# Differential attention in a decoder layer: in each half of a slot the scores by query and their masks stand in front of the scores by key

## The chip, the cores and the metric

One core of a Trainium2 chip runs the whole layer as one program. The metric is the device time of one execution in microseconds (us), as the median of several executions. A profile, taken on one execution, gives every instruction's start and duration on the engines: TensorE (PE, with its weight loads shown apart as PEld), VectorE (DVE), ScalarE (ACT), GpSimd (POOL) and SyncE (SP), which here issues transfers.

## What is computed

A decoder layer over 16 batches of 256 tokens of width 512, in float32: differential self-attention, cross-attention and a mixture of experts, each with a layer norm ahead of it and a residual. The change touches the first of the three:

```python
q1, q2 = split(x @ wq.T); k1, k2 = split(x @ wk.T); v = x @ wv.T    # 32 query heads, 8 groups, width 16
q1, k1, q2, k2 = rope(...)
a1 = softmax(q1 @ k1.T * scale + causal)
a2 = softmax(q2 @ k2.T * scale + causal)
attn = (a1 - lam_full * a2) @ v * (1 - LAMBDA_INIT)
x = x + attn @ wo.T
```

## The kernel before, in words

Differential attention runs first, for some 1,200 us; then come cross-attention and the experts. Its unit is half a batch: 16 of the 32 heads, with both branches (`br` 0 and 1) side by side on rows 0 to 63 and 64 to 127 of TensorE. A half `j` is cut into six slots `q` = 0 to 5, and every engine's program is a list of such slots, written out by hand in a `step(j, q)` of its own. There is no scheduler: each engine runs its list in order and waits on semaphores.

Scores are made twice. The scores by query (`query_scores`, line 851, into the PSUM banks `d_m`) stand with queries on the partitions and serve only to find each row's maximum, which VectorE takes (lines 670 and 676). The scores by key (`key_scores`, line 814, into the two banks `d_e`) come a slot or more later, with keys on the partitions and the negated maxima in two added rows; ScalarE raises them (line 548) into `d_probs`, which `weigh_values` (line 883) multiplies with the values into `d_o`. Causal masks are added by small matmuls: `query_masks` (line 864) where the scores cover the first tokens, `key_masks` (line 828) on the diagonal blocks.

In TensorE's slot there are two halves, `g2` = 0 and 1. Each makes a pair of key score matmuls (one for each branch) and a set of query scores (four matmuls, or eight and four masks, called short and long below). Between the halves stand, in the slots that have them, a turn of the weighted values that ScalarE copied out in the slot before (`turn_values`, `d_o_sb`), the turn of the negated maxima (`turn_max`, `d_nm`, in slot 3) and a projection of 12 matmuls (line 782). Behind the second half come `weigh_values`, the turn of projected heads (`turn_item`, `d_tok`), and turns of rows (`d_attn`, `d_x_sb`).

Three waits order the slot. Key scores wait until ScalarE has emptied both `d_e` banks, that is for the exponentials of the pair before (`key_banks`); query scores wait until VectorE has read the `d_m` banks that they write, three banks in a ring that projections share; and turns wait for their input and for one of two banks `d_t`. ScalarE's slot is: the exponentials of the first pair, the high part of projected heads (`d_tok`, line 516), those of the second pair, the copy of maxima (line 540, slot 3), the copy of weighted values (line 557, in slots 0, 1, 3 and 5), copies of turned heads (line 533), and the high part of turned rows (line 506). GpSimd takes the low part of the heads (line 464).

Two halves make one batch: the even half `j` carries the output projection of an earlier batch in slots 4 and 5 and query projections in slots 1 and 2; the odd half carries the key projections (slots 1 and 2) and two query projections (slots 3 and 4). Slots 0 of both halves, slot 3 of the even and slot 5 of the odd half have no projection.

Of the kernel before, what the change touches and what calls it, by code (L numbers as in the profile page):

```python
# [141 lines left out]
def differential_attention(nc, ctx, memory, x, w_qkv, w_o, lambdas, rope, ident, causal, x1, weights, w_exp, x_sorted, prepared):  # L142
# [99 lines left out]
    def live(h):  # L242

        return 0 <= h < H

    def quad_after(j, q):

        g = QS * j + q + 1
        return g if 0 <= g < QS * H else None

    def scores_in(j, q):

        h, first = (j + 1, BEAT * (q + QS // 2)) if q < QS // 2 else (j + 2, BEAT * (q - QS // 2))
        return [(h, k) for k in range(first, first + BEAT)] if live(h) else []

    def item_in(j, q):

        h = j + AHEAD
        i = {1: 4, 2: 5}.get(q) if h % 2 else {1: 0, 2: 1, 3: 2, 4: 3}.get(q)
        return (h // 2, i) if live(h) and i is not None else None  # L260

    def slot_before(j, q):
        return (j, q - 1) if q else (j - 1, QS - 1)
# [6 lines left out]
    def batch_out(j):  # L270

        return j // 2 - 1 if j % 2 == 0 and j >= 2 else None
# [9 lines left out]
    def turn_in(j, q):  # L282

        h, k = (j - 1, 3) if q == 0 else (j, TURNS.get(q))
        return 4 * h + k if live(h) and k is not None else None
# [461 lines left out]
    def tensor(pe):  # L747
# [23 lines left out]
        def evacuated(which, n):  # L771
            for k in range(2):
                slot, u = PLACE[which, n, k]
                pe.wait_ge(t_free[slot], u + 2)

        def project(name, w_hi, w_lo, lo, n, t):

            slot, u = PLACE[name]
            pe.wait_ge(m_free[slot], u + 1)
            parts = [(a, w, c) for a, w in ((tr_hi, w_hi), (tr_hi, w_lo), (tr_lo, w_hi)) for c in range(DC)]  # L780
            for k, (a, w, c) in enumerate(parts):
                ins = mm(m_ps[slot][:, 0:n], a[:, c, t * P:t * P + P], w[:, c, lo:lo + n],
                         start=(k == 0), stop=(k == len(parts) - 1))
            ins.then_inc(m_full[slot], 1)

        def project_heads(n, i):
            what, t = ITEMS[i]
            lo, width = (2 * D, 384) if what == "k" else (what * 512, 512)
            if i in (0, 2, 4):
                evacuated("x", n)  # L790
            project(("proj", n, i), wq_hi, wq_lo, lo, width, t)
# [8 lines left out]
        def key_banks(g, g2):  # L800

            h, q = divmod(g, QS)
            if q == 0 and g2 == 0:
                pe.wait_ge(nm_placed, h * 32 + 33)
            for br in range(2):
                pe.wait_ge(e_free[br], 2 * g + g2 + 1)
# [27 lines left out]
        def query_scores(h, k):  # L834

            half, par, s = h % 2, h // 2 % 2, h % SLOTS
            gi, r = divmod(k, 3)
            if k == 0:
                pe.wait_ge(q_stacked[s], (h // SLOTS + 1) * 128)
                if half == 0:  # L840
                    pe.wait_ge(k_stacked[par], (h // 4 + 1) * 128 + 32)
            banks_ = [PLACE["score", h, k, br] for br in range(2)]
            for slot, u in banks_:
                pe.wait_ge(m_free[slot], u + 1)
            t, first, count = (0, REP * gi, REP) if r == 0 else (1, REP * gi + 2 * (r - 1), 2)
            n = P * (t + 1)
            for a in range(count):
                for br in range(2):
                    lo, hi = 64 * br, 64 * br + ROWS
                    slot = banks_[br][0]  # L850
                    ins = mm(m_ps[slot][:, a * n:a * n + n], q_st[lo:hi, s, first + a, t * P:t * P + P],  # L851
                             k_st[lo:hi, par, half * HALF_G + gi, 0:n], start=(a == 0), stop=(t == 1), skip_group_check=True)
                    if t == 1 and a == count - 1:
                        ins.then_inc(m_full[slot], 1)

        def query_masks(h, k):

            if k % 3:
                return
            for turn in range(2):  # L860
                for br in range(2):
                    slot, _ = PLACE["score", h, k, br]
                    lo, at = 64 * br, 64 * (br ^ turn)
                    ins = mm(m_ps[slot][:].rearrange("p (a k) -> p a k", a=REP)[:, :, at:at + 64], mask_t[lo:lo + 64, turn, :],
                             idb[lo:lo + 64, lo:lo + 64].unsqueeze(1).to_broadcast([64, REP, 64]),
                             start=False, stop=(turn == 1), skip_group_check=True)
                    if turn == 1:
                        ins.then_inc(m_full[slot], 1)
# [20 lines left out]
        def turn_values(i):  # L889

            pe.wait_ge(o_free, i + 2)
            transposes(("turn", i), [o_sb[:, i % 2, r * P:r * P + P] for r in range(REP)])

        def turn_max(h):
            pe.wait_ge(nm_ready, h + 1)
            transposes(("max", h), [nm[:].rearrange("p b a n -> p (b a n)")])

        def step(j, q):
            b, g, scores = batch_out(j), quad_after(j, q), scores_in(j, q)
            for g2 in range(2):  # L900
                if g2 and turn_in(j, q) is not None:
                    turn_values(turn_in(j, q))
                if g2 and q == 3 and live(j + 1):
                    turn_max(j + 1)
                if g2 and item_in(j, q):
                    project_heads(*item_in(j, q))
                if g2 and q in (4, 5) and b is not None:
                    if q == 4:
                        evacuated("attn", b)
                    project(("out", b, q - 4), wo_hi, wo_lo, 0, D, q - 4)  # L910
                if g is not None:
                    key_banks(g, g2)
                    key_scores(g, g2)
                    key_masks(g)
                if scores:
                    query_scores(*scores[g2])
                    query_masks(*scores[g2])
            if live(j):
                weigh_values(QS * j + q)
            if item_in(*slot_before(j, q)):  # L920
                turn_item(*item_in(*slot_before(j, q)))
            if rows_turned(j, q):
                n, k = rows_turned(j, q)
                pe.wait_ge(xn_ready, n * NT + NT)
                transposed_rows("x", n, k, x_sb)
            if values_turned(j, q):
                pe.wait_ge(attn_ready, 8 * b + 8)
                transposed_rows("attn", *values_turned(j, q), attn[:, b % 2, :, :])
# [1500 lines left out]
```

## Time and profile before

| | |
|---|---|
| median of 3 runs | 3205.55 us (3205.02 to 3212.35) |
| the profiled execution: its own time, and its span | 3204.99 us, 3203.2 us |
| busy share of the span: PE, PEld, DVE, ACT, POOL | 94%, 66%, 67%, 51%, 23% |
| granted TensorE clock over the span | 0.975 |

The span runs from the first to the last instruction on the engines; what the time has beyond it lies around the program. The busy share is an average over the whole layer. A wait of TensorE is idle time of the engine that carries the highest share.

### The profile page before, as it was taken

To read this page: it belongs to the slowest core of one execution; us is meant where nothing else is said; L and a number is where in the kernel's file an instruction comes from. 1 tells how busy PE (TensorE), PEld (TensorE's weight loads), DVE (VectorE), ACT (ScalarE), POOL (GpSimd) and SP (SyncE) were. 2 spreads that over 40 slices of the span, in tenths; PEclk is the share of its full clock that TensorE was granted. 3 is DMA by queue.
4 is the path that set the end of the run, shared out by engine and by line. 5 is a ranking of instruction groups with operands and counts; after the bars stand their busy time and mean duration, and the time that the engine had idled before them with its cause. 6 is when DMAs were issued, how large, how long until landed. Compare 5 with 4: busy or idle time off the path is not lost. (4 is left out here: it accounts for less than half of the span.)

```text
span 3203.2 us, 54060 instructions
## 1 busy us (share of the span) xinstructions
PE 3016.5 (94%) x19362; PEld 2112.7 (66%) x19362; DVE 2136.6 (67%) x4977; ACT 1625.7 (51%) x2781; POOL 734.2 (23%) x852
## 2 busy tenths in 40 slices
PE   4899999999999988999999977999999999999999
PEld 3566666666666654444444436888999999888887
DVE  3777777777777775788888835444666666555543
ACT  2455555555555554466666643333666666433332
POOL 2222222222222221344444321630000000111100
PEclk8999999999999997899999988999999999999999
DMA  4444445544455334577777626973666666766532
GB/s 107 92 91 95 95 99 106 109 91 96 98 106 109 68 79 121 152 212 217 222 205 221 177 96 236 328 260 122 245 246 239 238 240 237 281 224 222 194 128 78
DMA packets 283686, 527.16 MB, mean 165 GB/s; under 512 B 35086, under 2 KB 158734, under 8 KB 278302
## 3 DMA queue, kind: packets, MB, share of 16 engines
q1 hardware_dynamic: 259246, 377.01, 42.6%
q0 software_dynamic: 24176, 146.69, 13.0%
q8 instruction: 159, 2.61, 0.3%
q14 instruction: 105, 0.86, 0.1%
HBM read 294.82 MB, written 130.55 MB: 133 GB/s over the span
## 5 line engine op out<-in xcount | busy, mean ns | idle before, releaser
L548 ACT ACTIVATE d_probs<-d_e 128x512 f32<-128x512 f32 x768 | 417.3, 596 | 418.8 <-PE d_e L828 277.1
L2099 DVE TENSOR_TENSOR f_w_lo<-f_raw,f_w_hi 128x1536 fp32r<-128x1536 f32 (+1 forms) x205 | 350.1, 1708 | 269.4 <-ACT f_w_hi L2045 269.3
L676 DVE CUSTOM_DVE_ANT_0 d_m<-d_m,d_mask_w 128x256 f32<-128x256 f32 x1024 | 403.0, 456 | 71.7 <-PE d_m L851 70.4
L1288 ACT ACTIVATE c_probs<-d_e 128x512 f32<-128x512 f32 x512 | 281.4, 607 | 206.3 <-PE d_e L1477 205.9
L1377 DVE TENSOR_REDUCE c_mx<-d_m 128x1 f32<-128x512 f32 x512 | 320.5, 674 | 79.6 <-PE d_m L1467 79.3
L2292 PE MATMUL f_bank<-f_xh,f_w_hi 128*128 128x512 f32 (+2 forms) x1640 | 342.0, 331 | 22.5 <-DVE f_w_lo L2099 20.9
L2045 ACT CAST f_w_hi<-f_raw 128x1536 fp32r<-128x1536 f32 (+1 forms) x205 | 295.4, 1441 | 123.6 <-PE f_bank L2310 112.6
L2292 PE MATMUL f_bank<-f_xl,f_w_hi 128*128 128x512 f32 (+2 forms) x1640 | 338.7, 329 | 0.0
L2292 PE MATMUL f_bank<-f_xh,f_w_lo 128*128 128x512 f32 (+2 forms) x1640 | 338.7, 329 | 0.0
L2292 PEld LDWEIGHTS f_bank<-f_xh,f_w_hi 128*128 128x128 f32 (+1 forms) x1640 | 263.6, 184 | 56.8 <-issue 22.9
L2292 PEld LDWEIGHTS f_bank<-f_xh,f_w_lo 128*128 128x128 f32 (+1 forms) x1640 | 259.0, 185 | 27.8
L2292 PEld LDWEIGHTS f_bank<-f_xl,f_w_hi 128*128 128x128 f32 (+1 forms) x1640 | 259.0, 185 | 27.7
L2074 ACT CAST f_h_hi<-f_h 128x512 fp32r<-128x512 f32 (+2 forms) x205 | 102.2, 499 | 333.3 <-DVE f_h L2248 333.3
L1477 PE MATMUL d_e<-c_q_st,c_k_st 98*128 98x512 f32 x512 | 220.1, 433 | 13.7 <-ACT c_probs L1288 9.5
L2310 PE MATMUL f_bank<-f_w_hi,f_h_hi 128*128 128x512 f32 (+1 forms) x586 | 229.5, 392 | 1.6 <-DVE f_acc L2122 1.6
L2310 PE MATMUL f_bank<-f_w_lo,f_h_hi 128*128 128x512 f32 (+1 forms) x586 | 229.2, 391 | 0.0
L814 PE MATMUL d_e<-d_q_st,d_k_st 50*128 50x512 f32 x768 | 195.2, 502 | 35.6 <-ACT d_probs L548 32.3
L2310 PE MATMUL f_bank<-f_w_hi,f_h_lo 128*128 128x512 f32 (+1 forms) x586 | 228.2, 389 | 0.0
L1467 PE MATMUL d_m<-c_k_st,c_q_st 96*128 96x512 f32 x512 | 219.8, 437 | 1.6 <-DVE c_mx L1377 1.6
L851 PE MATMUL d_m<-d_k_st,d_q_st 48*128 48x128 f32 (+1 forms) x2048 | 205.0, 297 | 17.1 <-DVE d_mx L676 9.2
L883 PE MATMUL d_o<-d_probs,d_v_sb 128*32 128x512 f32 x1536 | 214.8, 633 | 0.0
L2071 ACT ACTIVATE f_act_g<-f_bank 128x512 f32<-128x512 f32 (+2 forms) x205 | 98.1, 479 | 207.9 <-PE f_bank L2292 207.9
(198 smaller groups left out, 5136.4 us busy)
## 6 DMA issues: line engine op xcount, KB each, us to landing
f_raw<-weights_in SPq DMA_DIRECT2D x88, 768.0 KB, 5.2
d_q_st<-d_q_tr SPq DMA_DIRECT2D x128, 256.0 KB, 5.4
x_sorted_scratch<-d_mask_w SPq DMA_DIRECT2D x78, 256.0 KB, 4.5
f_rows_in<-x_sorted_scratch SPq DMA_DIRECT2D x78, 256.0 KB, 3.0
y_sorted_scratch<-f_acc SPq DMA_DIRECT2D x78, 256.0 KB, 2.5
d_x_sb<-x_in SPq DMA_DIRECT2D x64, 256.0 KB, 4.4
d_q_st<-d_q_tr SPq DMA_DIRECT2D x128, 128.0 KB, 5.0
c_k_st<-c_kh SPq DMA_DIRECT2D x128, 128.0 KB, 3.1
```

Of the source, the lines that this page charges most:

```text
L548: a.activation(probs[:, g % PSLOTS, gi, :], e_ps[e % 2][:], ACT.Exp, scale=HD ** -0.5).then_inc(e_free[e % 2], 1)
L676: ins = v.tensor_tensor_reduce(half, half, mask_w[:], 1.0, LOWEST, ALU.add, ALU.max, mx[:, h % 2, br, first + a, t:t + 1])
L851: ins = mm(m_ps[slot][:, a * n:a * n + n], q_st[lo:hi, s, first + a, t * P:t * P + P], k_st[lo:hi, par, half * HALF_G + gi, 0:n], start=(a ...
L883: ins = mm(o_ps[to:to + 32, :], v_sb[:, h // 2 % SLOTS, kt, h % 2 * HALF_G + 2 * gp + g2, :], probs[:, g % PSLOTS, 2 * g2 + br, :], start= ...
L1288: a.activation(probs[g % PSLOTS][:, j, :], e_ps[e % 2][:], ACT.Exp, scale=XROWS ** -0.5).then_inc(e_free[e % 2], 1)
L1377: v.tensor_reduce(mx[:, n % 2, i:i + 1], m_ps[s][:], AX_X, ALU.max).then_inc(m_free[s], 1)
L1467: mm(m_ps[s][:], q_st[n % 3][0:96, h, c * P:c * P + P], k_st[n % 3][0:96, h, :], start=True, stop=True).then_inc(m_full[s], 1)
L1477: mm(e_ps[e % 2][:], k_st[n % 3][0:98, 4 * t + j, c * P:c * P + P], q_st[n % 3][0:98, 4 * t + j, :], start=True, stop=True).then_inc(e_ful ...
L2045: a.copy(w_of(w_hi, u), raw_of(u)).then_inc(w_hi_done, 1)
L2099: v.tensor_tensor(w_of(w_lo, u), raw_of(u), w_of(w_hi, u).bitcast(F32), ALU.subtract).then_inc(w_lo_done, 1)
L2292: ins = mm(dst, w[:, col:col + u.width], x[:, at % 2, c, 0:u.tokens], start=(m == 0), stop=(m == len(parts) - 1))
L2310: ins = mm(y_of(u.kind, u.n, t)[:], part[0:u.width, s, t * P:t * P + P], w[0:u.width, at:at + D], start=(u.first and m == 0), stop=(u.last ...
```

## The change

In `tensor(pe)`, in `step`, the two blocks at the end of each half change places. No instruction is added, removed or resized, and the lists of the other four engines are the same. The banks that each matmul writes are the same too.

```diff
@@ in step(j, q) of tensor(pe), inside "for g2 in range(2)" @@
                     project(("out", b, q - 4), wo_hi, wo_lo, 0, D, q - 4)
+                if scores:
+                    query_scores(*scores[g2])
+                    query_masks(*scores[g2])
                 if g is not None:
                     key_banks(g, g2)
                     key_scores(g, g2)
                     key_masks(g)
-                if scores:
-                    query_scores(*scores[g2])
-                    query_masks(*scores[g2])
             if live(j):
                 weigh_values(QS * j + q)
```

On TensorE, from slot 5 of an odd half to the first key pair of slot 1 of the even half behind it, the program of before reads (L814 key scores, L828 their masks, L851 query scores, L864 their masks, L883 weighted values, L765 turns):

```order
 L814 MATMUL d_e<-d_q_st,d_k_st 128x512 x2
 L828 MATMUL d_e<-d_idb,d_mask 128x4x64 x4
 L851 MATMUL d_m<-d_k_st,d_q_st 128x256 x4
 L814 MATMUL d_e<-d_q_st,d_k_st 128x512 x2
 L828 MATMUL d_e<-d_idb,d_mask 128x4x64 x4
 L851 MATMUL d_m<-d_k_st,d_q_st 128x256 x4
 L883 MATMUL d_o<-d_probs,d_v_sb 32x512 x4
 L765 MATMUL d_t<-d_idf,d_tok 128x128 x8
 L814 MATMUL d_e<-d_q_st,d_k_st 128x512 x2
 L828 MATMUL d_e<-d_idb,d_mask 128x4x64 x4
 L851 MATMUL d_m<-d_k_st,d_q_st 128x128 x8
 L864 MATMUL d_m<-d_idb,d_mask_t 128x4x64 x4
```

Behind these rows stands the turn of `d_o_sb`, and then the slot's second half. The changed program has in the same place:

```order
 L851 MATMUL d_m<-d_k_st,d_q_st 128x256 x4
 L814 MATMUL d_e<-d_q_st,d_k_st 128x512 x2
 L828 MATMUL d_e<-d_idb,d_mask 128x4x64 x4
 L851 MATMUL d_m<-d_k_st,d_q_st 128x256 x4
 L814 MATMUL d_e<-d_q_st,d_k_st 128x512 x2
 L828 MATMUL d_e<-d_idb,d_mask 128x4x64 x4
 L883 MATMUL d_o<-d_probs,d_v_sb 32x512 x4
 L765 MATMUL d_t<-d_idf,d_tok 128x128 x8
 L851 MATMUL d_m<-d_k_st,d_q_st 128x128 x8
 L864 MATMUL d_m<-d_idb,d_mask_t 128x4x64 x4
 L814 MATMUL d_e<-d_q_st,d_k_st 128x512 x2
 L828 MATMUL d_e<-d_idb,d_mask 128x4x64 x4
```

In slot 0 the long set of query scores now stands ahead of the first key pair, and between the two key pairs stand the turn and the short set, where the long set and the turn stood.

In slot 3 of an even half, on TensorE, before (L765 of `d_nm` is the turn of the maxima, of `d_tok` that of heads, of `d_attn` that of rows):

```order
 L814 MATMUL d_e<-d_q_st,d_k_st 128x512 x2
 L851 MATMUL d_m<-d_k_st,d_q_st 128x128 x8
 L864 MATMUL d_m<-d_idb,d_mask_t 128x4x64 x4
 L765 MATMUL d_t<-d_idf,d_nm 128x128
 L814 MATMUL d_e<-d_q_st,d_k_st 128x512 x2
 L851 MATMUL d_m<-d_k_st,d_q_st 128x256 x4
 L883 MATMUL d_o<-d_probs,d_v_sb 32x512 x4
 L765 MATMUL d_t<-d_idf,d_tok 128x128 x8
 L765 MATMUL d_t<-d_idf,d_attn 128x128 x4
```

and in the changed program:

```order
 L851 MATMUL d_m<-d_k_st,d_q_st 128x128 x8
 L864 MATMUL d_m<-d_idb,d_mask_t 128x4x64 x4
 L814 MATMUL d_e<-d_q_st,d_k_st 128x512 x2
 L765 MATMUL d_t<-d_idf,d_nm 128x128
 L851 MATMUL d_m<-d_k_st,d_q_st 128x256 x4
 L814 MATMUL d_e<-d_q_st,d_k_st 128x512 x2
 L883 MATMUL d_o<-d_probs,d_v_sb 32x512 x4
 L765 MATMUL d_t<-d_idf,d_tok 128x128 x8
 L765 MATMUL d_t<-d_idf,d_attn 128x128 x4
```

The short set of query scores moved from behind the second key pair to the place right behind the turn of the maxima.

## Rows read from the trace of the kernel before

**Rows 1.** Busy time by stretch: us; engines' busy us; PEclk, DMA share, GB/s.

```profile
646.00:650.00 4.00, 4.00 (x22) 2.11 (x14) 1.48 (x8) 2.49 (x6) 0.35 (x1) 0.57 0.25 73
766.60:841.34 74.74, 71.32 (x555) 45.49 (x554) 57.61 (x204) 41.16 (x79) 17.80 (x22) 0.98 0.46 98
841.34:914.50 73.16, 69.75 (x555) 44.87 (x554) 57.62 (x204) 41.15 (x79) 17.84 (x22) 1.00 0.46 100
```

**Rows 2.** Waits of PE, 841 to 988 us: total us, times, longest.

```profile
PE d_e L814 <- ACT d_probs L548: 2.9, 4, 1.1
PE d_t L765 <- DVE d_nm L689: 1.5, 2, 0.8
```

**Rows 3.** Timeline of PE, odd slot 5 to even slot 1: start, duration, [wait].

```profile
693.44 0.50 PE L814 MATMUL d_e<-d_q_st,d_k_st 50*128 50x512 f32 x2
...
695.50 0.50 PE L814 MATMUL d_e<-d_q_st,d_k_st 50*128 50x512 f32 x2 [1.09 <-ACT d_probs L548]
...
696.41 1.07 PE L883 MATMUL d_o<-d_probs,d_v_sb 128*32 128x512 f32 x8
697.41 1.09 PE L765 MATMUL d_t<-d_idf,d_tok 128*128 128x128 f32 x8
698.43 0.50 PE L814 MATMUL d_e<-d_q_st,d_k_st 50*128 50x512 f32 x2
...
699.73 0.66 PE L765 MATMUL d_t<-d_idf,d_o_sb 128*128 128x128 f32 x4
700.76 0.50 PE L814 MATMUL d_e<-d_q_st,d_k_st 50*128 50x512 f32 x2 [0.38 <-ACT d_probs L548]
...
702.80 0.49 PE L814 MATMUL d_e<-d_q_st,d_k_st 50*128 50x512 f32 x2
...
703.46 0.66 PE L765 MATMUL d_t<-d_idf,d_o_sb 128*128 128x128 f32 x4
```

**Rows 4.** Timeline of ACT, even slots 0 and 1.

```profile
701.57 1.09 ACT L548 ACTIVATE d_probs<-d_e 128x512 f32<-128x512 f32 x2 [0.94 <-PE d_e L828]
702.80 0.59 ACT L557 COPY d_o_sb<-d_o 128x512 f32<-128x512 f32 x1
703.36 1.09 ACT L548 ACTIVATE d_probs<-d_e 128x512 f32<-128x512 f32 x2
```

**Rows 5.** Timeline of PE, the tail: key scores without query scores behind them.

```profile
1240.41 0.50 PE L814 MATMUL d_e<-d_q_st,d_k_st 50*128 50x512 f32 x2
...
1241.07 1.06 PE L883 MATMUL d_o<-d_probs,d_v_sb 128*32 128x512 f32 x8
```

**Rows 6.** Timeline of POOL, odd slot 5.

```profile
695.95 1.29 POOL L464 TENSOR_TENSOR d_tok<-d_rot_c,d_tok 128x512 f32<-128x512 f32 x1 [3.01 <-ACT d_tok L516]
```

**Rows 7.** Timeline of PE, even slot 3.

```profile
718.91 0.33 PE L765 MATMUL d_t<-d_idf,d_nm 128*128 128x128 f32 x1 [0.75 <-DVE d_nm L689]
719.16 0.50 PE L814 MATMUL d_e<-d_q_st,d_k_st 50*128 50x512 f32 x2
719.60 0.50 PE L851 MATMUL d_m<-d_k_st,d_q_st 48*128 48x256 f32 x4
720.03 1.06 PE L883 MATMUL d_o<-d_probs,d_v_sb 128*32 128x512 f32 x8
...
722.50 0.63 PE L765 MATMUL d_t<-d_idf,d_attn 128*128 128x128 f32 x4 [0.39 <-ACT d_q_tr L533]
```

**Rows 8.** Timeline of DVE, even slot 3.

```profile
717.80 0.69 DVE L633 TENSOR_TENSOR d_tr_lo<-d_t,d_tr_hi 128x512 fp32r<-128x512 f32 x1 [1.71 <-ACT d_tr_hi L506]
...
718.77 1.28 DVE L670 TENSOR_REDUCE d_mx<-d_m 128x4 f32<-128x512 f32 x2
```

**Rows 9.** Timeline of ACT, even slot 3.

```profile
721.16 0.59 ACT L557 COPY d_o_sb<-d_o 128x512 f32<-128x512 f32 x1 [0.16 <-PE d_o L883]
721.77 1.07 ACT L533 CAST d_q_tr<-d_t 128x512 fp32r<-128x512 f32 x2
```

**Rows 10.** Timeline of PE, odd slots 0 and 1.

```profile
663.07 0.50 PE L814 MATMUL d_e<-d_q_st,d_k_st 50*128 50x512 f32 x2
...
665.13 0.49 PE L814 MATMUL d_e<-d_q_st,d_k_st 50*128 50x512 f32 x2
...
669.18 0.93 PE L782 MATMUL d_m<-d_wq_hi,d_tr_hi 128*128 128x384 f32 x4 [0.24 <-DVE d_tr_lo L633]
```

## Prediction

> **What bounds the kernel now.** I read the busy time by stretch first, over one batch of differential attention at a time, since the change touches that stage alone. A batch takes 73.16 us, of which TensorE is busy 69.75; VectorE has 57.62 and ScalarE 41.15 [rows 1]. So TensorE sets the pace, and what it waits is what the order of its list can win or lose. The table of waits says for what: in two batches 2.9 us, in four waits, for ScalarE's exponentials in front of key scores, and 1.5 us for the negated maxima in front of their turn [rows 2]. The timelines then show where these waits lie: nearly all in slots without a projection. In odd slot 5 the second key pair waits 1.09 us, in the even slot 0 behind it 0.38 [rows 3]; in even slot 3 the turn of the maxima waits 0.75 and a turn of rows 0.39 [rows 7]. Elsewhere a projection of some 3 us stands between the two halves and covers nearly everything. The neighbouring batch shows one thing more: it took 74.74 us with the same instruction counts, and its granted clock was 0.98 instead of 1.00 [rows 1].
>
> **The change, part by part.** Nothing is added, so the cost of the matmuls themselves is asked first, then each place where TensorE waits.
>
> *The matmuls.* A masked key pair with a short query set behind it takes 0.91 us up to the weighted values (695.50 to 696.41) [rows 3]. A masked key pair alone takes 0.66 (1240.41 to 1241.07) [rows 5]. So a short set costs 0.25 when it shares the stretch with a key pair, and a long one 0.64 (698.43 to 699.73 is 1.30, less 0.66) [rows 3]. Both operations split the array into two row halves, and a half of a slot keeps one run of them between two full-array operations, as before. I therefore cost the swap by itself at nothing. The trace has no query set directly ahead of a key pair, so the far end is a set that shares nothing with the pair behind it. The nearest row is the short set behind an unmasked pair, 0.43 up to the weighted values (719.60 to 720.03) [rows 7]; 0.43 less 0.25 is 0.18, in 360 halves 65 us. The other end is nothing too, since a set that already shares the whole stretch has no more to share. The Trainium skill, TensorEngine Tiling (Array Packing), section Key Properties, says that changing the tiling mode drains TensorE. By that rule the swap costs nothing, since the number of changes stays; the trace has no row on a query set ahead of keys to agree or not.
>
> *The floor between two key pairs.* After a masked pair starts, its exponentials start 0.81 us later (700.76 to 701.57), run 1.09, and the next pair starts 0.14 after their end (702.66 to 702.80) [rows 3, 4]: together 2.04, and the 2.06 from 693.44 to 695.50 is that floor. Before, a first query set, then the turn, lay between the two pairs; now the turn and the second set do. Before, the second set lay outside this stretch, and now the first set does. Where the first is the long one and the second short (slots 0 and 3), 0.39 us less cover is left.
>
> *Odd slot 5.* Both sets are short. The first key pair starts 0.25 later, and so does the second (695.75), but behind it only 0.66 remains, so the weighted values start at 696.41 as before. Yet ScalarE's cast of the heads stands behind the first exponentials, and GpSimd behind that: its 695.95 plus 1.29 ends at 697.24, just ahead of the turn at 697.41 [rows 3, 6]. Shifted by 0.25 it ends at 697.49, so the turn starts near 697.6: 0.2 late.
>
> *Even slots 0 and 1.* The turn ends at 698.62, the long set at 699.26, and there the first key pair starts. The second can start 2.06 later, at 701.32, against 700.76. Its exponentials start at 702.13 and end at 703.22; then ScalarE copies the weighted values in 0.59, to 703.83 [rows 4], and the turn in slot 1, which stood at 703.46, 0.07 after that copy's end, can start at 703.90. Before, a query set lay between the key pair and this turn and covered the copy; now the turn follows the key pair at once. Loss up to here: **0.44 us**, the 0.2 of slot 5 included. A projection follows and takes no part of it back, because nothing on TensorE is idle there.
>
> *Even slot 2, odd slot 2.* The same turn waits for the same copy, but the key pair before it has no mask, and its exponentials start 0.56 after it (702.80 to 703.36) [rows 3, 4], 0.25 sooner. I take **0.1 us each**, between 0 and 0.44.
>
> *Even slot 3.* The turn of the maxima hangs on VectorE's split of the rows turned before (717.80, released by ScalarE), not on the query scores [rows 8]; its 0.75 stays. Behind it the second query set now comes at once, at 719.16, but its bank is read by the first of the two reduces that start at 718.77 and take 1.28 together; it is free near 719.45, and the set starts near 719.55, as it does now (719.60) [rows 7, 8]. The second key pair follows at 719.80 in place of 719.16. Everything that ScalarE does from there is 0.64 late: exponentials, maxima, weighted values (which lose their 0.16 of waiting), turned heads; and the turn of rows at 722.50 waits for these [rows 7, 9]. 0.64 less 0.16 gives **0.5 us**, between 0.2 (what the weighted values are late) and 0.64.
>
> *Odd slots 0 and 1.* The two key pairs stand 2.06 apart now, without a wait [rows 10]. The long set moves the first to 663.71, the floor puts the second at 665.77, the weighted values at 666.43, against 665.13 plus 0.91: 0.39 late. The projection of slot 1 (669.18) already waits for VectorE's split, which follows ScalarE's [rows 10], so all of this shows: **0.4 us**.
>
> *Sum.* 0.44 + 0.1 + 0.5 + 0.4 + 0.1 = 1.54 us a batch. Key and query scores meet in the slots of 30 of the 32 halves, 15 batches: 23 us. The bounds are 0 and 0.44 + 0.44 + 0.64 + 0.4 + 0.44 = 2.36 us, or 35.
>
> *The clock.* At 646 to 650 us, right behind even slot 3, the granted clock is 0.57 [rows 1], most of it at the lower level, 1.2 GHz; the batch with such a fall takes 1.58 us longer (74.74 against 73.16). There are three such falls in the 15 batches (at 424, 646 and 792 us; one row stands for them), all behind the waits of even slot 3. The change makes these waits longer: 0.75 and 0.39 [rows 7] are 1.14, and 0.5 comes to it. I estimate 8 falls in place of 3: 5 x 1.58 = 8 us, between 0 and 12 x 1.58 = 19.
>
> Against the profiled execution's 3204.99 us, which stands 0.6 below the median of the runs: 3205 + 23 + 8 = **3236 us**.
>
> **Rivals.** *The slack takes it.* Waits that come later on ScalarE shrink as TensorE comes later, and what I add is only moved. For it: odd slot 5 shows such a balance. Against it: behind each loss stands a projection with TensorE busy throughout. Time: within 0.3% of now, 3205.
>
> *Faster: the query scores fill the waits for exponentials.* If the first set in front of a key pair gave ScalarE the time that the pair now waits for, the 1.47 us a batch in odd slot 5 and even slot 0 would go: 15 x 1.47 = 22, so 3183. It decides from 10 / 15 = 0.7 us a batch, and if TensorE waited in front of first pairs. Against it: both waits stand in front of second pairs [rows 3], and there one set is put in as one is taken out.
>
> *The clock falls much oftener, or the swap costs on the array.* Falls in every batch at both places where waits grow, behind even slot 3 and odd slot 0, are 30 less 3, 27 x 1.58 = 43 us, with the 23 some 3271. A set that shares half as little as the far end above costs 32 us, which with 23 gives 3260, and the far end 3293. For it: the falls of now already stand where waits cluster. The Trainium skill, TensorE: Matmul & The Clock Gate, section A second HAM failure mode, describes short idles between groups of matmuls that make the clock fall and rise over and over; by it the time would be this rival's. The trace agrees so far as three falls in 15 batches go.
>
> **How the numbers follow.** About 0.3%, or 10 us, is what a measurement of this kernel tells from no change. My forecast (3215 to 3258) has 0.60, the balance 0.22, the faster case 0.09, the last 0.09. Slower is 0.60 + 0.09 = 0.69. The range leaves out most of the faster case and half of the last: 3198 to 3264; the forecast's own range is 3215 to 3258.
>
> **What would show it.** Right: a batch of about 74.7 us at full clock; a wait of some 0.5 in front of the second key pair in slot 0 of both halves (0.38 and none now); turns of weighted values that wait for ScalarE's copy in slots 1 and 2; in even slot 3 a wait of query scores for VectorE; more windows at the lower clock. Wrong: key pairs that no longer wait in odd slot 5, query sets in front of key pairs that take more than 0.25 and 0.64, or falls of the clock at other places.

## The result, and the profile after

| | before | after |
|---|---|---|
| median of 6 runs, us | 3208.16 (3205.02 to 3214.38) | 3242.16 (3225.26 to 3245.78) |
| ratio, with 95% interval | | 1.0099 [1.0086, 1.0111] |
| profiled execution (span), us | 3204.99 (3203.2) | 3234.89 (3233.1) |
| its mean granted clock | 0.975 | 0.974 |

The changed kernel is slower by 34 us. The forecast was 3236, in a range of 3198 to 3264. Busy time by stretch gives a place to the 29.9 us between the two profiled executions. The first fence is the kernel before: the start up to the same point of a batch, 13 steady batches, and the end of the stage. The columns are those of [rows 1].

```profile
101.10:204.10 103.00, 93.83 (x757) 60.84 (x757) 81.36 (x294) 57.23 (x109) 27.73 (x31) 1.00 0.46 95
204.10:1159.40 955.30, 911.32 (x7202) 585.13 (x7202) 748.62 (x2653) 535.04 (x1015) 231.66 (x286) 0.99 0.46 97
1159.40:1281.70 122.30, 101.31 (x639) 51.81 (x640) 74.26 (x228) 58.09 (x106) 18.34 (x23) 0.83 0.42 106
```

The second is the changed kernel: the same three stretches, then one batch at full clock and one place where the clock fell.

```profile
102.30:214.00 111.70, 101.39 (x757) 63.42 (x757) 78.31 (x294) 56.24 (x108) 27.49 (x31) 0.94 0.43 88
214.00:1195.60 981.60, 930.50 (x7202) 580.46 (x7202) 718.32 (x2653) 527.88 (x1015) 229.74 (x286) 0.99 0.44 94
1195.60:1312.90 117.30, 100.12 (x639) 51.04 (x640) 72.14 (x230) 58.35 (x107) 18.34 (x23) 0.84 0.45 111
743.71:818.69 74.98, 70.97 (x555) 44.32 (x555) 55.26 (x205) 40.53 (x79) 17.69 (x22) 1.00 0.45 97
288.00:298.00 10.00, 8.88 (x47) 5.26 (x46) 5.30 (x19) 6.25 (x12) 1.28 (x1) 0.66 0.12 34
```

The counts of the steady stretch are equal (7202 matmuls in both), so only waits, the overlap of neighbouring matmuls and the clock can differ. The 13 batches give 26.3 us, the start 8.7 (its clock went from 1.00 to 0.94), and the end gives 5.0 back. The start's part is not shown to be the change's: e_keys_short and f_mixed below, whose order is that of before or nearly so, have a fall of the clock there too (from 114 us). Where a batch of before took 73.16 us [rows 1], one of after takes 74.98. TensorE is idle for 4.01 us of it in place of 3.41, and busy for 70.97 in place of 69.75 with the same matmuls. So only 0.6 us of the loss shows as waits; the timeline below shows what the rest is.

The waits of TensorE in two batches of the changed kernel, 773.34 to 923.30 us, answer to [rows 2] (total, times, longest):

```profile
PE d_e L814 <- ACT d_probs L548: 1.6, 4, 0.6
...
PE d_t L765 <- DVE d_nm L689: 1.5, 2, 0.8
PE d_m L851 <- DVE d_mx L670: 1.3, 4, 0.4
PE d_m L851 <- DVE d_mx L676: 1.2, 2, 0.6
```

Key scores wait less for ScalarE's exponentials, 1.6 in place of 2.9. In return the query scores (L851) now wait 2.5 us for VectorE's maxima; two batches of before had no such wait [rows 2].

To see where the batch grew, I cut it at the start of each slot's weighted values. A stretch has the name of the slot whose weighted values end it: "even 0" runs from those of odd slot 5 to those of even slot 0.

| stretch, us | odd 0 | 1 | 2 | 3 | 4 | 5 | even 0 | 1 | 2 | 3 | 4 | 5 | sum |
|---|---|---|---|---|---|---|---|---|---|---|---|---|---|
| before | 4.54 | 6.49 | 5.50 | 6.31 | 7.12 | 4.98 | 5.26 | 6.18 | 6.15 | 6.04 | 8.83 | 5.75 | 73.15 |
| after | 4.94 | 6.48 | 5.64 | 6.33 | 7.26 | 4.98 | 5.77 | 6.21 | 6.29 | 6.28 | 8.86 | 5.90 | 74.94 |

(74.95 by unrounded starts.) The loss is 1.80 us a batch, half of it in slot 0 of the two halves (0.40 and 0.51).

The timeline of TensorE from odd slot 5 to even slot 1 of the changed kernel answers to [rows 3]:

```profile
717.89 0.39 PE L814 MATMUL d_e<-d_q_st,d_k_st 50*128 50x512 f32 x2
...
719.11 0.50 PE L851 MATMUL d_m<-d_k_st,d_q_st 48*128 48x256 f32 x4 [0.59 <-DVE d_mx L676]
719.84 0.50 PE L814 MATMUL d_e<-d_q_st,d_k_st 50*128 50x512 f32 x2 [0.23 <-ACT d_probs L548]
...
720.51 1.07 PE L883 MATMUL d_o<-d_probs,d_v_sb 128*32 128x512 f32 x8
721.62 1.09 PE L765 MATMUL d_t<-d_idf,d_tok 128*128 128x128 f32 x8
722.65 0.66 PE L851 MATMUL d_m<-d_k_st,d_q_st 48*128 48x128 f32 x8
...
723.30 0.48 PE L814 MATMUL d_e<-d_q_st,d_k_st 50*128 50x512 f32 x2
...
723.95 0.66 PE L765 MATMUL d_t<-d_idf,d_o_sb 128*128 128x128 f32 x4
724.53 0.51 PE L851 MATMUL d_m<-d_k_st,d_q_st 48*128 48x256 f32 x4
725.62 0.50 PE L814 MATMUL d_e<-d_q_st,d_k_st 50*128 50x512 f32 x2 [0.58 <-ACT d_probs L548]
...
726.28 1.07 PE L883 MATMUL d_o<-d_probs,d_v_sb 128*32 128x512 f32 x8
...
727.64 0.50 PE L814 MATMUL d_e<-d_q_st,d_k_st 50*128 50x512 f32 x2
728.08 0.65 PE L765 MATMUL d_t<-d_idf,d_o_sb 128*128 128x128 f32 x4
```

Read two distances here. In even slot 0 the two key pairs stand 2.32 us apart (723.30 to 725.62), and they stood 2.33 apart before (698.43 to 700.76 [rows 3]): this is a floor. Ahead of the first pair there now stands the long query set, so the pair starts 1.68 behind the turn of the tokens, where it was 1.02; behind the second pair the short set is gone, 0.66 to the weighted values in place of 0.91. In odd slot 5 the wait of 1.09 has become two: 0.59 in which the second query set waits for VectorE, and 0.23 for ScalarE.

The rows also show how waiting time turns into busy time. Where nothing holds them, a set directly ahead of a pair costs what it did behind it: the long set and the pair take 1.30 together (722.65 to 723.95), as before (698.43 to 699.73 [rows 3]). But the second pair waits 0.58 behind the short set, and then they share nothing: the set takes its 0.51, and the pair 0.66 up to the weighted values, where the two took 0.91 before (700.76 to 701.67).

ScalarE in even slots 0 and 1 of the changed kernel, to be held against [rows 4]:

```profile
724.38 1.08 ACT L548 ACTIVATE d_probs<-d_e 128x512 f32<-128x512 f32 x2 [0.94 <-PE d_e L828]
726.41 1.08 ACT L548 ACTIVATE d_probs<-d_e 128x512 f32<-128x512 f32 x2 [0.94 <-PE d_e L828]
727.41 0.58 ACT L557 COPY d_o_sb<-d_o 128x512 f32<-128x512 f32 x1
```

The exponentials of the first pair start 1.08 behind it (723.30 to 724.38), those of the second 0.79 (725.62 to 726.41). That is the 0.3 by which the floor of even slot 0 is longer than the 2.04 from its second pair to the next one before (700.76 to 702.80 [rows 3]). The delay lies neither in the pair nor in work that ScalarE has: the first pair's masks end at 724.01, the second's at 726.35, so the exponentials start 0.37 behind them in the one case and 0.06 in the other, and ScalarE has been idle since 723.44 (its casts at 722.37 take 1.07). What holds it there is open.

Even slot 3 of the changed kernel, TensorE, for [rows 7]:

```profile
743.71 0.33 PE L765 MATMUL d_t<-d_idf,d_nm 128*128 128x128 f32 x1 [0.75 <-DVE d_nm L689]
744.40 0.50 PE L851 MATMUL d_m<-d_k_st,d_q_st 48*128 48x256 f32 x4 [0.36 <-DVE d_mx L670]
744.71 0.42 PE L814 MATMUL d_e<-d_q_st,d_k_st 50*128 50x512 f32 x2
745.06 1.06 PE L883 MATMUL d_o<-d_probs,d_v_sb 128*32 128x512 f32 x8
746.08 1.09 PE L765 MATMUL d_t<-d_idf,d_tok 128*128 128x128 f32 x8
747.58 0.63 PE L765 MATMUL d_t<-d_idf,d_attn 128*128 128x128 f32 x4 [0.41 <-ACT d_q_tr L533]
748.13 0.51 PE L851 MATMUL d_m<-d_k_st,d_q_st 48*128 48x256 f32 x4
...
749.04 0.66 PE L765 MATMUL d_t<-d_idf,d_o_sb 128*128 128x128 f32 x4
```

The last two rows are of slot 4: a short set and a masked pair behind it, without a wait, take 0.91 (748.13 to 749.04), what the pair and the set took before in the other order [rows 3].

And ScalarE there, for [rows 9]:

```profile
745.21 1.08 ACT L548 ACTIVATE d_probs<-d_e 128x512 f32<-128x512 f32 x2 [0.56 <-PE d_e L814]
...
746.32 0.62 ACT L557 COPY d_o_sb<-d_o 128x512 f32<-128x512 f32 x1
746.82 1.10 ACT L533 CAST d_q_tr<-d_t 128x512 fp32r<-128x512 f32 x2
```

The new wait of 0.36 stands where it was forecast, behind the turn of the maxima. The weighted values start 1.35 behind that turn (743.71 to 745.06), 1.12 before [rows 7].

### The profile page after: what moved, and what is told of

Same layout as the page of the kernel before. It is cut to its first block and busy times, and to the rows that moved or that the text cites. A ratio compares the mean times of both kernels' runs of the same rounds, so it can differ in the third digit from the quotient of the medians.

```text
span 3233.1 us, 54060 instructions
## 1 busy us (share of the span) xinstructions
PE 3037.9 (94%) x19362; PEld 2108.4 (65%) x19362; DVE 2100.2 (65%) x4977; ACT 1617.6 (50%) x2781; POOL 728.1 (23%) x852
## 5 line engine op out<-in xcount | busy, mean ns | idle before, releaser
L851 PEld LDWEIGHTS d_m<-d_k_st,d_q_st 48*128 48x128 f32 x2048 | 151.0, 192 | 176.2 <-issue 144.4
L851 PE MATMUL d_m<-d_k_st,d_q_st 48*128 48x128 f32 (+1 forms) x2048 | 220.8, 314 | 40.5 <-DVE d_mx L676 19.7
L883 PE MATMUL d_o<-d_probs,d_v_sb 128*32 128x512 f32 x1536 | 213.6, 629 | 0.0
```

The lines of the kernel that those rows point to most:

```text
L883: ins = mm(o_ps[to:to + 32, :], v_sb[:, h // 2 % SLOTS, kt, h % 2 * HALF_G + 2 * gp + g2, :], probs[:, g % PSLOTS, 2 * g2 + br, :], start= ...
```

## The experiments

My theory was that of the prediction: ScalarE sets a floor between the two key pairs of a slot (the least distance at which they can start), and what stands outside that stretch is added to it. Its first rival was that a batch simply pays for each half in which the query set comes first (by the array, or by a later key pair), so that the parts of the change add up. A second was that the order of the matmuls itself costs time on the array. In every kernel only the condition `first`, or one operation, is changed. A batch is read at full clock; "falls" are the places between 140 and 1180 us of the one profile where the granted clock, read in steps of 2 us, is below 1.

| kernel | median, us (runs) | ratio to before | batch, us | falls |
|---|---|---|---|---|
| before | 3207.9 to 3210.5 | | 73.15 | 3 |
| after | 3242.16 (6) | 1.0099 [1.0086, 1.0111] | 74.95 | 4 |
| a_slot0 | 3224.79 (6) | 1.0049 [1.0032, 1.0067] | 74.23 | 1 |
| b_not0 | 3226.07 (6) | 1.0047 [1.0028, 1.0065] | 74.26 | 7 |
| c_first | 3241.63 (6) | 1.01 [1.0083, 1.0116] | 75.18 | 8 |
| d_second | 3240.48 (6) | 1.0096 [1.008, 1.0112] | 74.93 | 6 |
| e_keys_short | 3183.17 (5) | 0.992 [0.9906, 0.9933] | 72.36 | 5 |
| e_queries_short | 3206.87 (11) | 0.9997 [0.9988, 1.0006] | 73.10 | 9 |
| f_mixed | 3214.68 (11) | 1.0016 [1.0007, 1.0025] | 73.25 | 6 |
| g_keys_fill | 3204.56 (12) | 0.9987 [0.9976, 0.9998] | 73.14 | 0 |
| h_queries_fill | 3224.25 (6) | 1.0046 [1.0031, 1.0062] | 75.04 | 0 |
| i_keys_both | 3155.14 (5) | 0.9832 [0.9814, 0.9849] | 71.73 | 1 |
| j_queries_both | 3162.69 (5) | 0.9858 [0.9841, 0.9876] | 72.03 | 4 |

**Which slots pay.** The query scores come first in slot 0 alone (a), or in all slots but 0 (b).

```diff
+                first = q == 0        # b_not0: q != 0
+                if scores and first:
+                    query_scores(*scores[g2])
+                    query_masks(*scores[g2])
                 if g is not None:
...
-                if scores:
+                if scores and not first:
```

> The query scores stand first in slot 0 of every half only; the other slots are as before. Theory (a floor between two key pairs: the exponentials of one pair must end before the next pair starts; a swap costs where the other work between two pairs is less than the floor): 0.41 us in odd slot 0 and 0.50 in even slot 0, as in the trace of the changed kernel, and about 0.3 in even slot 1, where no query set is left between the second pair of slot 0 and the first of slot 1. 1.2 us a batch, 15 batches: 18 us slower, +0.56%. Rival 1 (the swap costs the same in each half of a slot, by the array or by issue): 2 of 12 slots of 1.82 us, 0.30 us a batch, 5 us, +0.14%. Rival 2 (mostly the clock): slower by whole falls of 1.6 us, in the granted clock and not in batches at full clock.

> The query scores stand first in all slots but 0. Theory: 0.15 us each in slot 2 of both halves, odd slot 4 and even slot 5, 0.23 in even slot 3, and some 0.1 back in even slot 1: 0.73 us a batch, 11 us slower, +0.34%. Rival 1 (the same cost in each half): 10 of 12 slots of 1.82 us, 1.52 us a batch, 23 us, +0.7%.

In a the batch grows by 1.08 us, in b by 1.11. Two of twelve slots alone cost more than half of what the whole change does; an equal share for each half would have put 0.30 there. The two parts together make 2.19, more than the 1.80 of the whole. In b the size was missed (0.73 expected). Odd slot 4 and even slot 5 lose what was expected (7.28 and 5.91); but even slot 0, whose order is that of before, takes 5.38 and not 5.26, and even slot 1 does not win the 0.1.

**Which half pays.** The query scores come first in the first half of each slot alone (c), or in the second alone (d).

```diff
+                first = g2 == 0       # d_second: g2 == 1
```

> Only the first half of each slot has its query scores first, so that only the turn is left between the two key pairs of a slot without a projection. Theory (floor): even slots 5 to 1 0.78 us a batch, odd slot 0 0.64, even slot 3 0.28, odd slot 4 0.14: 1.84 us a batch, 28 us slower, +0.86%: as much as the whole change, with half of the moves. Rival 1 (each half bears its part): half of the whole change, 14 us, +0.43%.

> Only the second half of each slot has its query scores first, so that both query sets stand between the key pairs of a slot, and none between the second pair of a slot and the first of the next. Theory (floor): nothing lost in slots 0 and 5; 0.38 us in each of four places where weighted values alone stand between the pairs (into even slots 1 and 2, odd slot 2 and even slot 5; the one into even slot 1 is paid for by slot 0), 0.23 in even slot 3: 1.4 us a batch, 20 us slower, +0.63%; with the run with only the first halves it adds up to 48 us, much more than the whole change. Rival 1: half of the whole change, 14 us, +0.43%, and the two together give the whole change, 27 us.

Each alone costs about as much as both: 2.03 and 1.78 us a batch, 1.80 for the whole. The ratios add up to 1.96% where the change has 0.99%. So the parts do not add up, and the first rival falls. The waits of one batch say why. First c_first (826.4 to 901.61):

```profile
PE d_e L814 <- ACT d_probs L548: 3.3, 4, 1.3
```

then d_second (588.33 to 663.25):

```profile
PE d_e L814 <- ACT d_probs L548: 1.3, 4, 0.3
PE d_m L851 <- DVE d_mx L676: 1.1, 1, 1.1
PE d_m L851 <- DVE d_mx L670: 0.9, 3, 0.4
```

In c both sets lie outside the stretch between the two key pairs, at most a turn or a projection covers the exponentials, and TensorE waits 3.3 us for ScalarE, where two batches of before have 2.9 [rows 2]. In d both lie inside, in odd slot 5 one directly behind the other, and the second waits until VectorE has read banks (2.0 us a batch). These are two different engines. The prediction had the wait for VectorE in even slot 3 alone, and for the other slots ScalarE's floor.

**Take the first floor away.** In both orders the exponentials of the weighted scores are computed on 128 of 512 columns (which part is left out stands in the expectations).

```diff
-                a.activation(probs[:, g % PSLOTS, gi, :], e_ps[e % 2][:], ACT.Exp, scale=HD ** -0.5)...
+                n = 512 if g < PSLOTS else 128
+                a.activation(probs[:, g % PSLOTS, gi, 0:n], e_ps[e % 2][:, 0:n], ACT.Exp, scale=HD ** -0.5)...
```

> The order of before. From the third quad on, the exponentials are taken of 128 of the 512 columns only, and the factors of the attention are zero, so that the attention adds nothing: a kernel that leaves work out, to shorten ScalarE's part of the floor between key pairs. Theory (floor): the two waits in front of second key pairs, 1.47 us a batch, go for the most part: 15 to 21 us faster than before, -0.5 to -0.65%. Rival (exponentials are not what TensorE waits for): no change.

> The order of the change, with the same short exponentials and zero factors as the run e_keys_short. Theory (floor): of 1.82 us a batch the parts that hang on VectorE's reading of the banks stay (even slot 3 0.23, odd slot 4 0.15, odd slots 0 and 5 some 0.2 each), 0.8 us a batch, so that the difference to e_keys_short is about 12 us, less than half of the 27 us between the two orders with full exponentials. Rival 1 (cost in each half, on the array): the difference stays at 27 us. Rival 3 (VectorE's banks alone make the difference): it stays at 27 us too, and the trace shows it as waits for lines 670 and 676.

The two batches now differ by 0.74 us (73.10 less 72.36) and not by 1.80, so ScalarE's floor made more than half of the loss. What is left stands mostly in front of query scores. A row of e_queries_short in odd slot 0, whose stretch takes 4.69 and not 4.37 (its lines are one higher):

```profile
525.65 0.50 PE L852 MATMUL d_m<-d_k_st,d_q_st 48*128 48x256 f32 x4 [0.27 <-DVE d_mx L671]
```

Not each slot goes that way: even slot 1 takes 6.51 in e_keys_short and 6.16 in e_queries_short, so 0.74 is what is left on balance. The times differ by more, 23.7 us, the profiled executions by 20.9: 13 batches give 16.4 of these (9.6 at full clock, the rest with 4 more falls), and the start 4.7.

**Use it.** If ScalarE's floor were all, it should pay to put more query sets under it where TensorE waited in before: in even slot 0 one on either side of the turn, and one ahead of the first key pair of even slot 1.

```diff
+                first = j % 2 == 0 and (q, g2) in ((0, 1), (1, 0))
```

> The query scores stand first only in the second half of even slot 0 and in the first half of even slot 1, the places where by the theory they cost nothing and cover something: in slot 0 both sets then lie between the key pairs. Theory: the weighted values of slot 0 start 0.25 us sooner and the turn of slot 1 0.15 to 0.25 sooner: 2 to 4 us faster than before, -0.1%, at the edge of what can be measured; no slower than before in any case. Rival 1 (cost in each half): 2 of 24 halves of 1.82 us, 0.15 us a batch, 2 us slower.

It did not: 1.0016, and a batch of 73.25 us, not under 73.15. TensorE in even slots 0 and 1 of f_mixed:

```profile
706.16 0.50 PE L851 MATMUL d_m<-d_k_st,d_q_st 48*128 48x256 f32 x4 [0.29 <-DVE d_mx L670]
...
708.36 0.50 PE L851 MATMUL d_m<-d_k_st,d_q_st 48*128 48x256 f32 x4 [0.20 <-DVE d_mx L676]
```

The wait for exponentials is gone from there, and the second query sets wait for VectorE. With this my theory needed its second half: two floors of nearly equal length lie over each other, and moving a set from one only uncovers the other.

**Take both floors away.** As e, and VectorE's maxima too read a quarter of each row.

```diff
-                                        m_ps[slot][:].rearrange("p (a k) -> p a k", a=count),
+                                        m_ps[slot][:].rearrange("p (a k) -> p a k", a=count)[:, :, 0:32],
-                        ins = v.tensor_tensor_reduce(half, half, mask_w[:], 1.0, LOWEST, ALU.add, ALU.max,
+                        ins = v.tensor_tensor_reduce(half[:, 0:64], half[:, 0:64], mask_w[:, 0:64], 1.0, LOWEST, ALU.add, ALU.max,
```

> As e_keys_short (the order of before, exponentials of 128 of 512 columns, attention factors zero), and VectorE takes its maxima of a quarter of the columns only (32 of 128, 64 of 256), with the exponentials' scale zero so that all stays finite: both that TensorE waits for in front of a second half are short. It leaves most of the softmax out. For the comparison with j_queries_both; alone some 0.8 to 1.5 us a batch faster than before, at 72 us a batch.

> The order of the change, with the same cuts as i_keys_both. Theory (two floors of nearly the same length, ScalarE's exponentials and VectorE's reading of the banks, and nothing on the array): with both cut the orders differ by 0.2 us a batch or less at full clock, 3 us, where they differed by 0.74 with short exponentials and by 1.80 with none cut. Rival (a cost of the order on the array, query scores ahead of key scores): 0.7 us a batch stays.

The batches differ by 0.29 us (72.03 less 71.73, unrounded starts), the times by 7.6. Of 1.80 us 1.06 went with ScalarE's work and 0.45 with VectorE's. What is left is nearly all in one place, the stretch of even slot 0 (5.13 against 4.80), and TensorE's rows of j_queries_both there, with one of ScalarE, say what it is:

```profile
539.87 0.48 PE L815 MATMUL d_e<-d_q_st,d_k_st 50*128 50x512 f32 x2
...
541.11 0.50 PE L852 MATMUL d_m<-d_k_st,d_q_st 48*128 48x256 f32 x4
541.55 0.49 PE L815 MATMUL d_e<-d_q_st,d_k_st 50*128 50x512 f32 x2
540.96 0.45 ACT L549 ACTIVATE d_probs<-d_e 128x128 f32<-128x128 f32 x2 [0.94 <-PE d_e L829]
```

ScalarE's floor is short there, but not gone. The exponentials start 1.09 behind the first pair, take 0.45, and the second pair starts 0.14 after them, 1.68 behind the first. So it stands 0.44 behind its set, where 0.34 would do (717.55 to 717.89 in after), and shares less with it: set and pair take 1.10 up to the weighted values at 542.21, and pair and set 0.90 in i_keys_both (539.07 to 539.97). The other 0.12 is the turn of the tokens, 1.11 behind odd slot 5's weighted values and 0.99 in i: it starts at 538.20, just after GpSimd's low part ends (536.86 and 1.28 make 538.14). Nothing is left for a price of the order on the array, which the 0.91 and 1.30 in both orders show more directly. The Trainium skill, TensorEngine Tiling (Array Packing), section Key Properties, says that changing the tiling mode drains TensorE; as the order leaves the number of changes as it was, this agrees, though no run here shows the drain itself.

**Keep the clock up.** In both orders five transposes of the identity fill the wait ahead of the turn of the maxima, into the bank that the turn then overwrites.

```diff
+            if h % 2:
+                slot, u = PLACE["max", h]
+                pe.wait_ge(t_free[slot], u + 1)
+                for _ in range(5):
+                    nc.tensor.transpose(t_ps[slot][:, 0:P], idf[:], idf[:])
             pe.wait_ge(nm_ready, h + 1)
```

> The order of before, with five more transposes of the identity (128 x 128) in even slot 3, into the bank that the turn of the maxima writes behind them, so that TensorE works in the 0.75 us in which it waited there. Theory (the clock falls because of the waits around even slot 3): no falls, or one, in place of 3 in a profile; 2 to 5 us faster than before; batches at full clock stay at 73.15 us. Rival (falls come by the time of day of the clock gate, whatever the waits): 3 falls or more, no change.

> The order of the change with the same five transposes in even slot 3. Theory: batches at full clock stay at 74.95 us, and the falls behind even slot 3 go or become fewer; 15 x 1.80 = 27 us slower than before is left of some 32, with the falls of before gone too 22 to 27, +0.7 to +0.85%. Rival: as the change, +1.0%.

Even slot 3 of h_queries_fill shows the filler (L899), the turn without its wait, and the wait of query scores left as it was:

```profile
585.10 0.77 PE L899 MATMUL d_t<-d_idf 128*128 128x128 f32 x5
585.93 0.33 PE L765 MATMUL d_t<-d_idf,d_nm 128*128 128x128 f32 x1
586.62 0.51 PE L851 MATMUL d_m<-d_k_st,d_q_st 48*128 48x256 f32 x4 [0.36 <-DVE d_mx L670]
```

One of its batches, then the stretch of time that stood for 13 batches of after (in h it is no whole number of them):

```profile
585.93:660.97 75.04, 71.70 (x560) 44.89 (x560) 55.27 (x205) 40.56 (x79) 17.75 (x22) 1.00 0.45 97
214.00:1195.60 981.60, 937.64 (x7306) 587.31 (x7306) 721.80 (x2665) 529.80 (x1020) 230.98 (x287) 1.00 0.44 94
```

The batch is not shorter (75.04 against 74.95), and yet the run takes 3224 us and not 3242: no fall is left between 140 and 1180 us. One profile with few falls proves little (a_slot0 and i_keys_both have one), but the six times agree: 3222 to 3228 us, where the changed kernel has 3225 to 3246. So some 18 us of the changed kernel's time were the clock's. The order of before wins perhaps 4 us by the same filler: g_keys_fill stands at 0.9987 [0.9976, 0.9998], an interval that just leaves out 1. The Trainium skill, TensorE: Matmul & The Clock Gate, section A second HAM failure mode: psum-queue depth-cycling, describes brief idles between groups of matmuls, after which the clock falls and rises again and throughput is lost. The runs agree: five transposes in a wait of 0.75 us take the falls away.

## Why the prediction came out as it did

The direction held, the mechanism in the main, and nearly the size: 3236 us forecast, 3242 measured. That the sum comes so near is in part luck: even slot 3 took 0.23 us a batch less than forecast, and places that the forecast left out took 0.29 more. The two terms can be told apart by the runs' mean clock, since the time follows it. At 0.980 a run of after took 3225.26, and one of before, taken beside the fills, 3199.81: 25 us at one clock. At 0.972 there are 3241.38 and 3242.94 against 3215.18, 27 us. These stand for the order's own waits, forecast at 23. The other 7 to 9 of the 34 us are the lower clock of most runs, forecast at 8. The medians of the fills give 20 us for the order (3224.25 less 3204.56) and 14 for the clock; but their clocks differ, and runs of the two at one clock stand 19 to 28 us apart (3227.57 against 3201.97 to 3208.44 at 0.977, 3222.08 and 3224.36 against 3196.18 at 0.981). So the order's part is some 19 to 28 us, and the clock's the rest.

Step by step, in the forecast's order, per batch:

- **The matmuls at nothing.** Right for the swap by itself: 0.91 and 1.30 in either order. Missed was that a wait between a set and its pair ends their sharing, which shows as busy time: 1.22 us more a batch, and 0.45 in a_slot0 (70.20), where slot 0 alone is changed. In c_first and d_second, where sets and pairs stay together, a batch is busy for 69.89 and 69.83 us, as before.
- **Odd slot 5.** The weighted values came as before (4.98 us in both), as forecast. The turn of the tokens was 1.11 behind them in place of 1.00 [rows 3], so 0.11 late and not 0.2. Not forecast: the second query set's own wait of 0.59 for VectorE. It cost nothing there, since the key pair behind it had to wait another 0.23 for ScalarE.
- **Even slots 0 and 1, 0.44.** The sum held, its working in part. Measured from odd slot 5's weighted values, the turn in slot 1 comes 7.57 later (720.51 to 728.08), 7.05 before (696.41 to 703.46 [rows 3]): 0.52. The step that failed is "the second can start 2.06 later": the floor of this slot is 2.32, which [rows 3] had shown with the wait at its end. That the turn then follows ScalarE's copy held: the copy ends at 727.99 (727.41 and 0.58), and the turn starts 0.09 later, as it did 0.07 later before [rows 3, 4]. But the copy holds it by 0.1 only: the turn stands 0.44 behind its key pair (727.64 to 728.08), and 0.34 in odd slot 1, where the copy was done long before (766.70 to 767.04).
- **Slot 2, 0.1 each.** 0.14 in each half, but not by the copy. Ahead of the turn in odd slot 2 the key pairs stand 1.80 apart (695.89 to 697.69), the floor behind an unmasked pair. In even slot 2 the query set ahead of the second pair starts 1.13 behind the weighted values (732.50 to 733.63) and not 1.00 as in slot 0 (726.28 to 727.28): the first of VectorE's two reduces from 732.81, 1.27 together, ends shortly before.
- **Even slot 3, 0.5.** Mis-sized: 0.24, and 0.27 with the 0.03 of the next stretch. The key pair was late as said: its exponentials start 1.50 behind the turn of the maxima, 0.85 before. But the forecast carried this through ScalarE with 0.16 taken off. The heads' cast starts 3.11 behind the turn (743.71 to 746.82), 2.86 before (718.91 to 721.77 [rows 7, 9]), only 0.25 later. Only the copy stands right behind the exponentials now (they end at 746.29, it starts at 746.32); the cast waits for the token turn, 0.25 later as well (2.37 behind the turn of the maxima, 2.12 before), and follows the copy 0.50 apart in place of 0.61.
- **Odd slots 0 and 1, 0.4.** 0.40. Beside the floor the second query set waits 0.27 for VectorE there, as the rows below show.
- **Places left out.** Odd slot 4 (0.14) and even slot 5 (0.15). In the first the query set waits for VectorE: it starts 0.72 behind the turn of the heads (709.26 to 709.98), 0.59 before. In the second the first key pair stands on the floor, 2.04 behind the last of slot 4 (753.29 to 755.33). The prediction took projections to cover every floor outside of slots 0 to 3; ahead of slot 5's first half none lies.
- **Fifteen batches at 1.54.** 13 steady ones at 1.80 make 23.4 of the 26.3 us; the rest is clock. That the end of the stage would give 5.0 us back was not foreseen.
- **The clock, 8 falls in place of 3, +8 us.** The profiled execution has 4 in the steady batches, and a longer one in the start (the 0.94 there). The place was right, as the fills show: behind the waits of even slot 3. The number of falls in the one profile was not. By the times the term is about in place, 7 to 14 us.

TensorE in odd slot 0 of the changed kernel, which answers to [rows 10]:

```profile
762.08 0.47 PE L814 MATMUL d_e<-d_q_st,d_k_st 50*128 50x512 f32 x2
...
763.64 0.51 PE L851 MATMUL d_m<-d_k_st,d_q_st 48*128 48x256 f32 x4 [0.27 <-DVE d_mx L670]
764.11 0.50 PE L814 MATMUL d_e<-d_q_st,d_k_st 50*128 50x512 f32 x2
764.78 1.07 PE L883 MATMUL d_o<-d_probs,d_v_sb 128*32 128x512 f32 x8
```

Here the pairs stand 2.03 apart: VectorE lets the second set go at 763.64, which would let the pair go 0.34 later, at 763.98, and ScalarE's floor holds it to 764.11. Of the rivals, the slack did not take the loss (each slot keeps it in the table). The faster case failed as argued, and f_mixed adds why: where a set does fill the wait for exponentials, VectorE's banks are next. The rival of the clock was the right thing to fear, but not at a fall in every batch.

Of the signs named for a right forecast, the wait in front of the second key pair of odd slot 0 did not come as said: the set ahead of it waits 0.27 for VectorE, and the pair shows none.

What stays open: the 0.3 us more from the first key pair to its exponentials in even slot 0, in both orders; how the 34 us split between the order and the clock, beyond these bounds; and the end of the stage.

## What to carry to other kernels

Where two operations alternate on TensorE and each hands its banks to another engine, a swap that adds nothing still moves work out of the stretch that covers a handshake: look for the distance between two like operations that stays the same when their neighbours move, and do so for every engine that reads banks, since a second floor of nearly the same length can lie under the first, as it did here. Do not look for the loss in idle time alone: two operations that overlap when they are neighbours stop doing so when a wait falls between them, and that shows as busy time. Read such a floor in each slot from its own rows, not from the slot next door. And where the granted clock dips behind a short wait on TensorE, throwaway transposes there are a cheap thing to try.

## What the runs showed of the hardware

- The four falls of the changed kernel's steady batches each stand right behind the 0.75 us wait of even slot 3 (as at 288 to 298 us, where the granted clock is 0.66, so part of it at 1.2 GHz); nine such places have the wait and no fall. With five transposes (0.77 us) in this wait there was no fall in 13 batches of either order, though the waits of 0.36 and 0.4 stayed.
- The time of a run follows its mean clock, within one kernel: 3225.26 us at 0.980, 3234.89 at 0.974, 3242.94 at 0.972, 3245.78 at 0.970 in the changed one. Most of the scatter between runs is this.
- Where the exponentials hold it, the next key pair starts 1.95 to 2.06 us behind a masked one (2.04 at 700.76: 0.81 to the exponentials, 1.09 for them, 0.14 to the next pair), and 2.32 in even slot 0. Behind an unmasked pair it is 1.80.
- A short query set and a masked key pair take 0.91 us together in either order, a long one 1.30, as long as no wait stands between them; with a wait they take 0.51 and 0.66.
